# Weight splits and ternary rows moved to other stages, two stages fused into one, semaphores counted from zero

### What does this kernel compute?

```python
# 1. embedding: ternary rows of a 32000 x 256 table
scale = 1.0 / max(mean(abs(weight)), 1e-5)
h = (clip(round(weight * scale), -1, 1) / scale)[x]
# 2. causal attention, its output normed, added
y = attention(layernorm(h), Wq, Wk, Wv) @ Wo + bo
h = h + layernorm(y) * gamma + beta
# 3. mixture of 8 experts, two for each token
z = layernorm(h); probs = softmax(z @ gate_w.T + gate_b); top 2
h = h + sum over the two of gate_k * (relu(z @ w1[e] + b1[e]) @ w2[e] + b2[e])
# 4. attention with a bias by relative position
h = h + attention(layernorm(h), Wqkv) @ Wout + bout
# 5. three layers of +1/-1 weights
h = h + s2 * (relu(...) @ sign(k2))
```

### What does the change do?

Seven things change together.

- Semaphores of all stages but the first and the last count from zero: there are no increments at a stage's begin and no barrier there. A stage's semaphores are cleared by GpSimd at the begin of the next stage. Semaphores that outlive a stage are cleared at the end of the kernel.
- The weights of the first projection are loaded ahead of the table and split at the begin of the embed stage. Those of the second are split in the experts stage, behind its third tile.
- The ternary rows are computed in the first projection's stage, one sequence after the other, beside the norm.
- The first out stage and the route stage are one stage. Its norm rows are made by ScalarE, and the statistics of the second norm follow the residual sum of each sequence.
- The gate's weights are loaded ahead of the experts' weights; the gathers of the experts' first two tiles are issued in the experts stage.
- The ring of junk tiles in causal attention has 6 instead of 8 places, and some tiles share memory.
- The gated second expert output is written in place.

```diff
 class Stage:
-    def __init__(self, nc, name):
-        self.nc, self.name = nc, name
-        self.ctx, self.sems, self.zero_sems, self.kept_sems = ExitStack(), [], [], []
+    lasting, closed = [], []
+    def __init__(self, nc, name, from_one=False):
+        self.nc, self.name, self.from_one = nc, name, from_one
+        self.ctx, self.sems, self.zero_sems = ExitStack(), [], []
     def __enter__(self):
         return self
@@ -72,14 +70,26 @@
     def __exit__(self, kind, value, trace):
         self.ctx.close()
-        if kind is None:
-            self.nc.clear_and_free_semaphores(self.sems + self.zero_sems)
+        Stage.closed.extend(self.sems + self.zero_sems)
+    def count(self, n):
+        return n + 1 if self.from_one else n
...
     def begin(self):
-        for s in self.sems + self.kept_sems:
-            self.nc.gpsimd.sem_inc(s, 1)
-        self.nc.all_engine_barrier()
+        if Stage.closed:
+            self.nc.clear_and_free_semaphores(list(Stage.closed))
+            Stage.closed.clear()
+        if self.from_one:
+            for s in self.sems:
+                self.nc.gpsimd.sem_inc(s, 1)
+            self.nc.all_engine_barrier()
...
+    st = Stage(nc, "embed", from_one=True)
+    count = st.count
...
                 sp.dma_start(idx[:].bitcast(ids.dtype), ids.rearrange("b (t p) -> p (b t)", p=P),
                              ).then_inc(ids_in, 16)
+                weights.load(sp)
                 for s in range(SLOTS):
                     sp.dma_start(ring[:, s, :], pieces_of[:, 0, s, :]).then_inc(piece_in[s], 16)
...
+                weights.high(act)
...
-                act.wait_ge(chain, count(4))
-                act.wait_ge(gathered, 16 * TILES)
-                for b in range(SEQS + 1):
-                    if b < SEQS:
-                        if b >= 2:
-                            act.wait_ge(tern_ready, count(b - 1))
-                        nc.scalar.activation(scaled[:, b % 2], chunk(b), ACT.Copy, scale=scale[:, 0:1]
-                                             ).then_inc(scaled_ready, 1)
-                    if b:
-                        act.wait_ge(tern_ready, count(b))
-                        nc.scalar.activation(chunk(b - 1), tern[:, (b - 1) % 2], ACT.Copy, scale=step[:, 0:1]
-                                             ).then_inc(rows_done, 1)
             @block.vector
             def _(dve):
+                weights.low(dve)
...
+    def high(self, act):
+        nc = self.nc
+        act.wait_ge(self.loaded, 16 * self.loads)
+        for i, scale in enumerate(self.SCALE):
+            for c in range(DC):
+                nc.scalar.activation(self.in_order(self.hi, c, i * D), self.by_dim(self.wf, c, i * D), ACT.Copy,
+                                     scale=scale).then_inc(self.hi_ready, 1)
+        nc.scalar.activation(self.hi[:, :, 2 * D:], self.wf[:, :, 2 * D:], ACT.Copy).then_inc(self.hi_ready, 1)
+        for i, scale in enumerate(self.SCALE):
+            nc.scalar.activation(self.bias_q[:, i * DC:(i + 1) * DC], self.bias[:, i * DC:(i + 1) * DC], ACT.Copy,
+                                 scale=scale).then_inc(self.bias_scaled, 1)
+    def low(self, dve):
+        nc = self.nc
+        dve.wait_ge(self.loaded, 16 * self.loads)
+        for i, scale in enumerate(self.SCALE):
+            for c in range(DC):
+                dve.wait_ge(self.hi_ready, DC * i + c + 1)
+                nc.vector.scalar_tensor_tensor(
+                    out=self.in_order(self.lo, c, i * D), in0=self.by_dim(self.wf, c, i * D), scalar=scale,
+                    in1=self.in_order(self.hi, c, i * D).bitcast(F32), op0=ALU.mult, op1=ALU.subtract
+                    ).then_inc(self.lo_ready, 1)
+        dve.wait_ge(self.hi_ready, 2 * DC + 1)
+        nc.vector.tensor_tensor(self.lo[:, :, 2 * D:], self.wf[:, :, 2 * D:], self.hi[:, :, 2 * D:].bitcast(F32),
+                                ALU.subtract).then_inc(self.lo_ready, 1)
...
+                def scaled_rows(b):
+                    if b >= 2:
+                        act.wait_ge(tern_ready, count(b - 1))
+                    nc.scalar.activation(scaled[:, b % 2], ternary.rows(b), ACT.Copy, scale=ternary.scale[:, 0:1]
+                                         ).then_inc(scaled_ready, 1)
+                def ternary_rows(b):
+                    act.wait_ge(tern_ready, count(b + 1))
+                    nc.scalar.activation(ternary.rows(b), ternary.tern(b), ACT.Copy, scale=ternary.step[:, 0:1]
+                                         ).then_inc(rows_done, 1)
                 if mixture:
                     gate_second(0)
                     gate_second(1)
+                if ternary:
+                    scaled_rows(0)
+                    scaled_rows(1)
+                    ternary_rows(0)
+                    scaled_rows(2)
+                    ternary_rows(1)
+                    scaled_rows(3)
                 turn.on_scalar(nc, act, 0)
                 if mixture:
                     gate_second(2)
                     gate_second(3)
+                if ternary:
+                    ternary_rows(2)
+                    ternary_rows(3)
...
+                def thresholds(b):
+                    dve.wait_ge(scaled_ready, count(b + 1))
+                    if b >= 2:
+                        dve.wait_ge(tern_ready, count(b - 1))
+                    nc.vector.tensor_scalar(below[:, b % 2], scaled[:, b % 2], -0.5, None, ALU.is_lt
+                                            ).then_inc(below_ready, 1)
+                    dve.wait_ge(below_ready, count(b + 1))
+                    nc.vector.scalar_tensor_tensor(out=ternary.tern(b), in0=scaled[:, b % 2], scalar=0.5,
+                                                   in1=below[:, b % 2], op0=ALU.is_gt, op1=ALU.subtract
+                                                   ).then_inc(tern_ready, 1)
+                def statistics(b):
+                    if ternary:
+                        dve.wait_ge(rows_done, count(b + 1))
+                    norm.statistics(nc, dve, tile, b)
+                for b in range(2):
+                    if mixture:
+                        combine(b)
+                        statistics(b)
+                    if ternary:
+                        thresholds(b)
+                if ternary:
+                    statistics(0)
+                    statistics(1)
                 normalise(0)
-                if not mixture:
-                    low_weights()
+                if ternary:
+                    thresholds(2)
+                    thresholds(3)
...
-    JUNK = 8
+    JUNK = 6
...
+def out_and_route_stage(nc, name, ident, output, resid, xn, prefetch, gate_w, gate_b, gates, tile_expert, gather_row,
...
+                for on_chip, dram, arrived in prefetch:
+                    sp.dma_start(on_chip, dram).then_inc(arrived, 16)
...
-                pool.wait_ge(rows_stored, count(16 * SEQS))
-                pool.wait_ge(gather_known, count(1))
-                for t in range(2):
-                    feed.gather(pool, t)
...
+                output.wait(pe)
+                turn(0)
+                turn(1)
+                project(0)
+                turn(2)
+                project(1)
+                turn(3)
+                turn_gate()
+                project(2)
+                turn_normed(0)
+                project(3)
+                for b in range(SEQS):
+                    logits(b)
+                    if b + 1 < SEQS:
+                        turn_normed(b + 1)
...
+                for b in range(SEQS):
+                    rows_turned(b)
+                act.wait_ge(gw_ps, count(1))
+                nc.scalar.activation(gw_t[:], ps_w, ACT.Copy).then_inc(gw_ready, 1)
+                for b in range(SEQS):
+                    normed_rows(b)
+                    normed_turned(b)
...
+                def statistics(stats, mv, stats_ready, mv_ready, of, b):
+                    for j in range(TPS):
+                        v.bn_stats(stats[:, TPS * b + j, :], of(j)).then_inc(stats_ready, 1)
+                    dve.wait_ge(stats_ready, count(TPS * b + TPS))
+                    v.memset(settle[:], 0.0)
+                    for t in range(TPS * b, TPS * b + TPS):
+                        v.bn_aggr(mv[:, t, :], stats[:, t, :]).then_inc(mv_ready, 1)
+                def leave_psum(b):
+                    if b >= 2:
+                        dve.wait_ge(added, count(TPS * (b - 1)))
+                    for pair in range(TPS // 2):
+                        dve.wait_ge(y_ps, count(TPS // 2 * b + pair + 1))
+                        for j in (2 * pair, 2 * pair + 1):
+                            v.tensor_tensor(y[:, b % 2, j, :], ps_y[pair][:, j % 2], vector["bias"][:], ALU.add
+                                            ).then_inc(y_left, 1)
+                    dve.wait_ge(y_left, count(TPS * b + TPS))
+                    statistics(stats, mv, stats_ready, mv_ready, lambda j: y[:, b % 2, j, :], b)
+                def add_normed(b):
```

(101 more changed lines are left out.)

345 lines of the change are left out of this document (178 added, 167 removed).

### Where does the old version spend its time?

One profiled execution on the slowest core, in us unless ns is written; L12 is line 12 of the kernel. 1 busy time (PEld: TensorE's weight loads), 2 busy tenths in 40 slices (PEclk: granted clock), 3 DMA queues, 4 the chain that ended last, 5 costly groups with the idle time before them and its releaser, 6 DMA issues. The chain is left out here.

```text
span 1297.6 us, 24160 instructions
## 1 busy us (share of the span) xinstructions
PE 1008.1 (78%) x8166; PEld 746.4 (58%) x8167; DVE 681.8 (53%) x1929; ACT 589.6 (45%) x1114; POOL 218.8 (17%) x321
## 2 busy tenths in 40 slices
PE   0004838888756099999999829599999998599998
PEld 0003703333346099999999728377777777354554
DVE  2448657777375611111111068599999994723432
ACT  2445315665511033232323234599999994312221
POOL 5002005433312022222222111030000000200000
PEclk9999958999985589999999959799999999799999
DMA  9980974410092255555455238734040002000000
GB/s 347 427 344 31 291 202 119 113 51 2 2 292 66 73 184 171 193 172 192 170 194 169 93 127 269 216 113 99 3 99 2 3 3 58 1 1 16 16 17 17
DMA packets 79854, 160.74 MB, mean 124 GB/s; under 512 B 18957, under 2 KB 59477, under 8 KB 76437
## 3 DMA queue, kind: packets, MB, share of 16 engines
q1 hardware_dynamic: 75252, 147.27, 34.7%
q0 software_dynamic: 4512, 12.33, 2.8%
HBM read 124.90 MB, written 34.47 MB: 123 GB/s over the span
## 5 line engine op out<-in xcount | busy, mean ns | idle before, releaser
L1756 ACT ACTIVATE experts_h_t<-experts_ps_h,b1c 128x128 f32<-128x128 f32 x312 | 88.9, 368 | 228.7 <-PE experts_ps_h L1708 228.7
L1129 DVE CUSTOM_DVE_ANT_0 attn_core_neg<-attn_core_ps_s,neg_rel 128x512 f32<-128x512 f32 x256 | 168.8, 681 | 13.9 <-PE attn_core_ps_s L1029 12.1
L1085 ACT ACTIVATE attn_core_prob<-attn_core_neg,attn_core_row_min 128x512 f32<-128x512 f32 x256 | 173.7, 716 | 5.2 <-DVE attn_core_row_min L1129 5.1
L1038 PE MATMUL attn_core_ps_t<-ident,attn_core_prob 128*128 128x128 f32 x1024 | 159.6, 279 | 0.6 <-ACT attn_core_prob L1085 0.4
L1708 PEld LDWEIGHTS experts_ps_h<-experts_x_t,feed_w_of 128*128 128x128 f32 x1248 | 147.5, 195 | 2.5 <-issue 0.6
L1708 PE MATMUL experts_ps_h<-experts_x_t,feed_w_of 128*128 128x128 f32 x1248 | 147.8, 278 | 0.3 <-DVE experts_x_t L1776 0.3
L1719 PE MATMUL experts_ps_y<-w_all,experts_h_t 128*128 x624 | 141.0, 380 | 0.0
L1038 PEld LDWEIGHTS attn_core_ps_t<-ident,attn_core_prob 128*128 128x128 f32 x1024 | 119.0, 142 | 35.7 <-ACT attn_core_prob L1085 24.8
L921 DVE CUSTOM_DVE_ANT_0 attn_core_junk<-attn_core_ps_s,neg_causal 128x384 bf16<-128x384 f32 (+3 forms) x256 | 113.7, 485 | 42.4 <-PE attn_core_ps_s L796 41.2
L1719 PEld LDWEIGHTS experts_ps_y<-w_all,experts_h_t 128*128 128x128 f32 x624 | 115.9, 191 | 13.9
L877 ACT ACTIVATE attn_core_prob_t<-attn_core_ps_t 128x1024 f32<-128x1024 f32 (+1 forms) x96 | 83.9, 878 | 67.9 <-PE attn_core_ps_t L820 66.8
(11 more groups left out here) (237 smaller groups left out, 1590.5 us busy)
## 6 DMA issues: line engine op xcount, KB each, us to landing
feed_w_of<-in_L_ffn_w SPq DMA_DIRECT2D x39, 1024.0 KB, 4.7
embed_ring<-in_L_tok_weight SPq DMA_DIRECT2D x16, 2000.0 KB, 14.9
qk_scratch<-attn_qk_parts SPq DMA_DIRECT2D x32, 384.0 KB, 4.4
attn_q<-qk_scratch SPq DMA_DIRECT2D x6, 1536.0 KB, 9.5
attn_k<-qk_scratch SPq DMA_DIRECT2D x6, 1536.0 KB, 16.1
qk_scratch<-attn_qk_parts SPq DMA_DIRECT2D x32, 256.0 KB, 4.4
w_all<-in_L_ffn_w SPq DMA_DIRECT2D x8, 1024.0 KB, 10.7
qk_scratch<-attn_qk_parts SPq DMA_DIRECT2D x32, 128.0 KB, 5.2
```

What stands on the lines that cost most here:

```text
L1038: last = nc.tensor.transpose(ps_t[n % BANKS][:, kt * P:(kt + 1) * P], prob[:, slot, kt * P:(kt + 1) * P], ident[:])
L1085: nc.scalar.activation(prob[:, slot, 0:width[i]], neg[:, slot, 0:width[i]], ACT.Exp, bias=row_min[:, slot:slot + 1], scale=-1.0).then_inc( ...
L1129: nc.vector.tensor_tensor_reduce(neg[:, slot, 0:width[i]], ps_s[n % BANKS][:, 0:width[i]], neg_bias[:, lo:lo + width[i]], 1.0, BIG, ALU.ad ...
L1756: last = nc.scalar.activation(h_t[:, s, m, :], ps_h[s][m // PER_BANK][:, m % PER_BANK, :], ACT.Relu, bias=b1c[:, bass.ds(e * HC + m, 1)])
```

### How long did it take before?

| | |
|---|---|
| median of 3 runs | 1297.64 us (1297.38 to 1299.66) |
| the profiled execution: its time, its span | 1299.36 us, 1297.6 us |
| busy: PE, DVE, ACT, POOL | 78%, 53%, 45%, 17% |
| HBM read, written | 124.90 MB, 34.47 MB |
| chain that ended last | from 1109.68 us, in the signs stage, mostly PE |

### What happened to the run time?

Faster: a run takes 1.5% less time than it did.

The kernel takes 1279.09 us (median of 4 runs, 1276.42 to 1283.27); before, 1298.65 us over 4 runs. The ratio is 0.9848, with a 95% interval from 0.9819 to 0.9877: 19.6 us less. The profiled execution has a span of 1278.8 us.

What follows compares the result with a forecast made beforehand. The prediction took the kernel as bound by one stage after another, so that time between stages' critical work and stage heads count. Its terms, -5.5 + 6 - 14 - 4 - 4.5 - 5 = -27 us, gave 1270.5 us, range 1260 to 1283.

Steps and rivals of the forecast that it cites:

- five boundaries: Five other stage boundaries lose their increments and a barrier, about 1 us each: -5 us.
- fusing out and route: Last residual to logits, 28.7 us: three sequences' statistics (5.3 us) move before it, about 9.5 us remain behind: -14 us.
- The loads ahead of the table: Head of the first projection: eight small weight and bias loads issued before the table's stream take about 6 us: +6 us.
- From the scale to the first projection matmul: Ternary rows overlap the norm, weight splits leave, boundary shortens: 22.3 us becomes about 16.7 us, -5.5 us.
- Into the experts: Of PE's 10.92 us idle before the experts' first transpose, about 4 go, as gathers need not land before the barrier.
- Into the second projection: Weight splits (2.9 us) leave the front of DVE and the 12.65 us gap shrinks by about 1.5: -4.5 us.
- The way in which it would have been slower: Bias loads cost their most, weight splits hold up experts' matmuls, fusing gives only the boundary: about 1303 us; slower 0.03.

### Why was the prediction right in direction and range, and where it missed?

Predicted were 1270.5 us (1260 to 1283); measured, 1279.1 us, 19.6 us less than before instead of 27. Direction and range held, the range with 4 us to spare at its upper end. One large term was wrong, the fused stage by 8.4 us, and two smaller errors nearly cancelled, which was luck: the first projection gave 2.0 us more than predicted, the experts' begin 2.3 us less.

**The main cause of the gain is the boundaries between stages.** With increments, second barrier and clearing at a stage's own end put back and everything else left as changed, the kernel took 1291.7 us: 12.6 of the 19.6 us went (12 when each kernel is taken against the runs of before made beside it). By the idle time of all engines at eight boundaries the profile of that run has 12.7 us more than the changed kernel's. Between the kernel before and the changed one, the seven boundaries that both have became 11.3 us shorter: into the first projection 2.8 (3.11 to 0.30), into causal attention 2.1, into the first out 1.5, into the second projection 2.4, into the second attention 1.5, into the second out 1.3, and into signs, which keeps its increments, 0.3 longer. The prediction said about 1 us for each of five boundaries, 5 us, and had the others inside its other terms; those five gave 6.1 us (2.1, 1.5, 1.5, 1.3 and -0.3), though it had counted the one into signs among those that lose their increments.

**The step that failed: fusing out and route "gives 28.7 - 14.8, -14 us".** From the first matmul of out to the gate logits the stretch fell from 61.3 to 55.7 us, 5.6 us, the boundary between them included. Two parts missed. The prediction had the last residual 5.3 us later in the stage; it came 8.4 us later, 2.5 of them VectorE (DVE) waits (1.31 and 1.15) for the last projection, which TensorE ran in 5.6 us behind transposes that it had waited 6.9 us for. And it had 9.5 us from the last residual to the logits, summed from durations at the full clock; it was 14.8 us, with the granted clock at 0.50 there (the 1.2 GHz level) after TensorE's wait of 6.2 us, the logits of one sequence in 3.6 us. With 75 added matmuls whose results nobody reads in TensorE's waits the clock stayed at 1.00 to 0.96 (2.4 GHz), one sequence's logits took 1.85 us, the DVE waits were gone, and the tail took 10.85 us, near the 9.5. So the terms of the sum were near right for the full clock, and the step that failed was to take them for a stage that runs at the low one. The kernel before had shown it: VectorE waited 14.16 us for the logits, with a granted clock of 0.50 from 388 to 417 us. The waits are not the whole of it: there the clock was at 0.50 from 400 to 408 us too, where TensorE was busy for 8.00 of 8 us with transposes and the 8-column matmuls of the logits. The added matmuls filled the waits and also stood between those of the logits; which of the two kept the clock up was not tried apart. The Trainium skill, "TensorE: Matmul & The Clock Gate", section "HAM oscillation — how this bites in real kernels", describes for a loop that waits on DMA how idle gaps bring the clock down and leave the following matmuls slow; by that the tail is longer than a sum of full-clock rows, and the trace agrees (14.8 against 9.5 us).

How much this fusing is worth by itself: with out and route as two stages and the short boundary between them the kernel took 1281.5 us, 2.4 us more than fused, within the spread of the runs. Of the 5.6 us, 2.5 were gone with two stages too (58.8 us from out's first matmul to the logits), by the short boundary.

**The loads ahead of the table: +6 us predicted, +6.3 measured.** The table's first piece was issued at 7.98 instead of 2.87 us, and the scale for the ternary rows, for which the whole table is summed, came at 102.24 instead of 95.91 us. With these loads behind the table again and the split at the stage's end the scale came at 95.18 us, and the first projection matmul 4.5 us earlier than in the changed kernel; the whole time, 1277.4 us, was too scattered to show it. The reason given, the issue time, holds for the changed kernel: 5.1 of the 6.3 us are the later issue, with the DMA engines full behind it (a share of 1.00 from 20 us on), and the engines that sum the table were done with the weights at 16.95 us and then waited 3.22 (ScalarE) and 8.49 us (VectorE) for the table. But it does not follow that another queue saves it: with the same loads issued by ScalarE, beside a table stream that began at 2.62 us, the weights landed only at 34.7 us, the ring stood full until then because ScalarE and VectorE begin with them, the scale came at 106.9 us and the kernel took 1285.4 us.

**From the scale to the first projection matmul: -5.5 predicted, -7.5 measured.** This stretch fell from 22.4 to 14.9 us. With the old boundaries it took 17.5 us, so 2.6 of the 7.5 are the boundary; the predicted 16.7 us took only 0.8 off those 17.5. The order of operations was costed about right, the boundary too low.

**Into the experts: -4 predicted, about -1.7 measured.** The gathers no longer have to land before the barrier, but they now start 2.1 us behind the last routing work, where before they ran beside it; the first matmul still waits for them. Over the changed kernel and its variants the stretch from the logits to that matmul was 36.3 to 37.6 us, against 38.7 before.

**Into the second projection: -4.5 predicted, -5.9 measured** (2.4 at the boundary, 3.5 from there to its first q/k matmul). Then 3.0 us were given back before its last matmul. In the trace ScalarE waits longer for the stores of earlier q/k parts to DRAM (0.86, 0.83 and 1.07 us where before had one wait of 0.39), and the amount given back varies over the runs, from 1.3 to 4.2 us. That these stores pace the stage is read from the waits and was not tried.

**Not in the sum:** the semaphores that outlive their stage are cleared at the kernel's end, and from the last store's issue to the end of the span 4.5 us pass instead of 3.6.

**The way in which it would have been slower** did not come: the weight split inside the experts held up nothing that the traces show (their stretch took 285.3 to 286.8 us over the changed kernel and its variants, against 286.5 before).

Not tried one by one are the ring of junk tiles with 6 places, the earlier loads of the gate's weights, the gathers and the second expert output written in place. Causal attention, which has the smaller ring, took 1.2 us less than before up to the first matmul of out, and its boundary gave 1.5.

### What carries over to other kernels?

Price a stage boundary from the idle time of all engines together, and count its increments: here undoing one scheme of semaphores cost 12.6 of 19.6 us, more than all moved and fused work gave. Take the durations for a sum from rows at the clock that the stage has: the route stage ran at 0.50 before the change, and a sum of full-clock rows missed it by 5 us. If the waits are to be filled, begin with the first: one wait of 2.0 us left open put the next block of filler at the low clock, 8.20 instead of 5.60 us. A load put ahead of a stream costs the time by which the stream starts later (5.1 us here); issued beside the stream by another queue it cost more, as the stream's consumers needed it first and it landed last.

### What did the runs show of the hardware?

- The first part of the same fused stage ran at two granted clocks, 1.00 or about 0.65 over its first 10 us, with the same 1.03 us of wait before it and the same clock of 1.00 in the 10 us before that: 5.17 us from its first matmul to the first VectorE row in the changed kernel's profile, 7.85 us with the loads issued by ScalarE, the same code in this stage. This 2.7 us alone is as much as what fusing was worth. It may be part of why executions of one kernel differ by up to 7 us; each kernel has one trace, and what sets the clock there was not tried.
- TensorE at half clock did not recover by being busy with transposes and 8-column matmuls: from 400 to 408 us of the kernel before it was busy for 8.00 us at a granted clock of 0.50. Behind a block of 24 unread 128x128 matmuls, begun at 384.04 us at a clock of 0.50, it was at 1.00 from 390 us on.
- Issue of two bias columns took 1.24 us before any of the table's pieces was issued and 2.28 and 7.96 us behind the table's pieces.
